# A two-layer graph network: TensorE makes the first set of count products of a slot ahead of the slot's lot

## The edit

In each slot the list of windows to count is taken first; TensorE counts the first of them ahead of the lot, and the others where all stood before, behind the lot and the projection. The lists of the other engines and all waits stay as they are.

```diff
             for n in range(PL.slots):
+                windows = list(PL.win.get(n - LEAD, ()))
+                for w in windows[:1]:
+                    count(w)
                 if n < PL.nlot:
                     sum_lot(n)
                 if 1 <= n < R + 1:
...
                     project(T - 1, 0)
                     project(T - 1, 1)
-                for w in PL.win.get(n - LEAD, ()):
+                for w in windows[1:]:
                     count(w)
                 if n in PL.turn_at:
                     turn_keys(PL.turn_at[n])
```

## The program it belongs to

```python
edge_index = jnp.stack([src, dst])
h = jnp.maximum(_layernorm(x, axis=-1), 0.0)
x = x + _L0_gnn_ref(h, L0_gnn_weight, L0_gnn_bias, edge_index, edge_type_8)
h = jnp.maximum(_layernorm(x, axis=-1), 0.0)
x = x + _L1_gnn_ref(h, edge_index, L1_gnn_W, L1_gnn_b)
...
# layer 0: h_all = einsum('ni,roi->rno', node_repr, weight)
#          messages = segment_sum(h_all[edge_types, src], dst);  messages + bias
# layer 1: out = segment_sum(norm[:, None] * h[src], dst) + b;  leaky_relu(out, 0.2)
```

## Where the time went without the edit

| what | value |
|---|---|
| time, median of three runs | 2245.27 us |
| time of the profiled execution | 2251.67 us |
| its span | 2247.6 us |
| TensorE (PE) busy | 1955.7 us (87%) |
| ScalarE (ACT) busy | 1583.8 us (70%) |
| GpSimd (POOL) busy | 1619.8 us (72%) |
| VectorE (DVE) busy | 1253.6 us (56%) |
| mean granted TensorE clock | 0.946 |

### Its profile

The page is one execution under the profiler, slowest core; times in us unless marked ns, Lnnn a source line. Parts: engine busy times, 40 slices in busy tenths (PEclk is TensorE's granted clock), DMA queues, the critical chain, the costliest instruction groups (busy, mean ns, idle before and its releaser), DMA issues.

```text
span 2247.6 us, 43956 instructions
## 1 busy us (share of the span) xinstructions
PE 1955.7 (87%) x14027; PEld 1777.1 (79%) x14027; DVE 1253.6 (56%) x3564; ACT 1583.8 (70%) x3885; POOL 1619.8 (72%) x1719
## 2 busy tenths in 40 slices
PE   1477878887888799778989999999999999999998
PEld 1466777777788788777878889899999999998887
DVE  7466667568567765856676553233332333544458
ACT  6646777677777777767787886777686776776640
POOL 2777777777777777777777677777777777777716
PEclk8779999999999999989999999999999999999899
DMA  9534556556566655565566567665556565665658
GB/s 296 161 117 142 151 158 184 152 150 195 164 180 181 192 167 153 167 180 153 163 218 191 151 206 220 192 179 168 154 161 171 147 171 152 165 158 139 159 103 113
DMA packets 366984, 377.93 MB, mean 168 GB/s; under 512 B 238627, under 2 KB 288036, under 8 KB 366628
## 3 DMA queue, kind: packets, MB, share of 16 engines
q0 software_dynamic: 85312, 221.42, 35.7%
q1 hardware_dynamic: 236772, 110.05, 18.1%
q10 hardware_dynamic: 44672, 43.64, 5.9%
HBM read 299.78 MB, written 75.19 MB: 167 GB/s over the span
## 4 chain that ended last, share of the span: by engine, by line
PE 61%; ACT 10%; POOL 9%; issue 7%; DVE 6%; DMA 3%; ACTq 1%; DVEq 0%; SPq 0%; POOLq 0%
PE ps_slot L1669 21%; PE ps_proj L1685 14%; PE ps_slot L1731 13%; PE ps_aux L1731 9%; POOL rows_f L1131 8%; PE ps_slot L1699 3%; ACT gap_f L1375 3%; ACT staged_f L1310 3%; ACT wide_f L1368 2%; DMA rows_f<-table,idxT 2%; DMA abuf_f<-counts_d 1%; DVE hots_f L1559 1%; ACT onehot_f L1383 1%; DVE hots_f L1556 1%; DVE acc_f L1599 1%
## 5 line engine op out<-in xcount | busy, mean ns | idle before, releaser
L1131 POOL DMA_INDIRECT rows_f<-table,idxT x1612 | 1533.0, 951 | 508.3 <-issue 472.8
L1669 PE MATMUL ps_slot<-onehot_f,rows_f 128*128 128x128 f32 x6448 | 870.5, 288 | 126.2 <-DMA rows_f<-table,idxT 114.0
L1669 PEld LDWEIGHTS ps_slot<-onehot_f,rows_f 128*128 128x128 f32 x6448 | 825.6, 201 | 156.5 <-DMA rows_f<-table,idxT 127.3
L1375 ACT ACTIVATE gap_f<-iota,keyT 128x128 bf16<-128x128 bf16 x1614 | 527.2, 394 | 70.7 <-ACT staged_f L1310 49.4
L1310 ACT ACTIVATE staged_f<-ps_slot 128x392 uint8<-128x392 f32 x784 | 332.9, 493 | 158.5 <-PE ps_slot L1699 158.4
L1556 DVE TENSOR_TENSOR hots_f<-ps_slot,keys_f 128x392 bf16<-128x392 bf16 x784 | 277.9, 354 | 281.1 <-PE ps_slot L1699 280.5
L1383 ACT ACTIVATE onehot_f<-gap_f 128x384 f32<-128x384 bf16 x538 | 277.1, 515 | 128.4 <-PE ps_slot L1669 128.2
L1685 PE MATMUL ps_proj<-w0t,acc_f 128*128 128x256 f32 x1568 | 359.8, 384 | 2.3 <-DVE acc_f L1461 2.3
L1461 DVE TENSOR_TENSOR acc_f<-ps_slot,acc_f 128x256 f32 x538 | 227.5, 423 | 184.8 <-PE ps_slot L1669 121.7
L1368 ACT ACTIVATE wide_f<-abuf_f 128x512 fp32r<-128x512 uint8 (+1 forms) x477 | 256.8, 596 | 100.4 <-DMA abuf_f<-counts_d 43.6
L1685 PEld LDWEIGHTS ps_proj<-w0t,acc_f 128*128 128x128 f32 x1568 | 295.3, 193 | 38.9 <-DVE acc_f L1461 2.6
(11 more groups left out here) (164 smaller groups left out, 862.9 us busy)
## 6 DMA issues: line engine op xcount, KB each, us to landing
rows_f<-table,idxT POOLq DMA_INDIRECT x1612
abuf_f<-counts_d SPq DMA_DIRECT2D x57, 320.0 KB
stash_f<-table SPq DMA_DIRECT2D x14, 1280.0 KB, 9.0
table<-hs_f SPq DMA_DIRECT2D x48, 256.0 KB
xt_f<-in_x_dram SPq DMA_DIRECT2D x48, 128.0 KB
out_dram<-xt_f SPq DMA_DIRECT2D x48, 128.0 KB
xres<-in_x_dram SPq DMA_DIRECT2D x9, 640.0 KB, 14.1
table<-xres SPq DMA_DIRECT2D x9, 640.0 KB, 6.1
```

Source lines behind the costliest of these rows:

```text
L1131: eng.indirect_dma_start(rows0[:, k, c, :], None, V["table0"], bass.IndirectOffsetOnAxis(ap=idxT[:, n * LOT + c:n * LOT + c + 1], axis=0)) ...
L1375: last = eng.activation(gap[:, n % 2, c, :], iota[:, :], ACT.Abs, scale=-1.0, bias=V["key"][:, n * LOT + c:n * LOT + c + 1])
L1669: last = eng.matmul(o[:, b * W:(b + 1) * W], rows0[:, k, c, b * P:(b + 1) * P], onehot[:, n % HOTS, c, :], start=(c == 0), stop=(c == chun ...
```

## Measured

Change in run time: +1.6%.

The changed kernel took 2284.35 us (median of 8 runs, 2278.76 to 2287.72), beside 2247.96 us for the kernel before (8 runs, 2242.45 to 2252.86). The ratio is 1.0161, with a 95% interval of 1.0145 to 1.0177: slower by 36 us, where 4 us was forecast.

A forecast was written before the change was run, and what follows sets the result against it. GpSimd's gathers, one every 1.25 us, were taken to bound most of the kernel, and TensorE from 1340 us on. 10 us lost between 1000 and 1340 us, less about 6 us given back, made 4 us slower: 2249 us, range 2234 to 2265.

The forecast's parts named there:

- the price: Count stage: a first set after a slot of three needs that slot's first set evicted, its wait now ahead of the lot.
- the lost cover: Ahead of the lot: until now the lot covered 1.4 us of a late ScalarE; now the wait comes first.
- one late event in four of some 200 slots: Count stage: how often ScalarE's eviction was taken to come late, giving 25 us of TensorE before absorption.
- about 0.5 us worse: Net cost to TensorE of each late eviction in the count stage, by the prediction's sum.
- 1.4 us earlier: Per late eviction: the deadline moves ahead of the lot, so ScalarE must be done 1.4 us sooner.
- 0.42 us for the earlier set: Per late eviction: ScalarE can evict one set under the lot and so is some 0.42 us earlier.
- 0.5 us for freer later sets: Per late eviction: later sets no longer follow evictions at 0.42 us instead of 0.18 us, 0.5 us back.
- where the loss isn't absorbed: Only between 1000 and 1340 us: some 20 late events give 10 us; elsewhere TensorE's row waits, 40.9 us, absorb them.
- the give-back: Between 1000 and 1340 us: smoother ScalarE and VectorE return about 6 us of the 10 us lost.
- a loss reaches the end through GpSimd: GpSimd issues a gather every 1.25 us, waiting only where TensorE falls a whole ring of seven lots behind.
- Busy all the time: TensorE from 1340 us on, so what the count stage loses or gains reaches the end.
- The strongest other way (2235 us): Earlier first set prevents half the late evictions; about 10 us of GpSimd's waits go: 2235 us; chance of faster 0.33.

## Review

### Why the prediction was wrong

The main cause, stated outright: a count set is four products that fill one of three PSUM banks, which ScalarE evicts. The wait of a slot's first count set for the eviction of its bank now stands ahead of the lot (the twelve products, about 1.4 us, that sum gathered rows), so the lot no longer covers a late ScalarE. With that wait (and the one for the copied keys) put ahead of the lot and no product moved, the kernel took 2294.59 us against 2243.9 us, a ratio of 1.0225; with the eviction wait alone and the turned keys left out, 1.0173. Both orders are harsher than the changed kernel's: they leave no lot between the filling of a bank and the wait for it, where the kernels before and after both have one.

- **Right: what the price is and where it lies.** The prediction named the three count banks, the slots after a slot of three windows (where the bank was last filled in the slot just before), and the lost cover. With the first set ahead of the lot only in slots whose bank was counted in the slot before (and those of turned keys), the kernel took 2294.37 us, a ratio of 1.0213; only in the others, 2242.29 us, 0.9993. The direction was right too.
- **Wrong, and the term that failed first: "one late event in four of some 200 slots", at "about 0.5 us worse", 25 us in all.** Some 50 events is about the number of waits that showed already, 48. In the traces the eviction waits of TensorE went from 48 to 105, and their sum from 61.7 to 156.4 us: 94.7 us more, not 25 us. Most of the growth is at sets that waited for no eviction before: 69 of them, for 70.5 us. Their lateness had been hidden, and the trace of the kernel before shows it. There, at 160 of the 190 first sets that follow a slot of three (the turned keys left out), the eviction ended over 0.1 us after TensorE was done with all work ahead of the lot, and at 100 over 0.5 us after; only 34 of the 190 showed a wait for it. (The longest wait was 6.0 us there, not the 3.73 us of the one that was read.) At those 190 sets the waits grew by 98.6 us, 0.5 us each on the mean. That is the price foreseen for a late event, but met by an average over all of them; it confirms nothing of how the 0.5 us was made up (1.4 us earlier, less 0.42 us for the earlier set, less 0.5 us for freer later sets).
- **Wrong: where the loss isn't absorbed.** The prediction set 40.9 us of row waits between 300 and 1250 us against the new waits, and let the loss through only from 1000 to 1340 us, where GpSimd waited already: 10 us. But the row waits lie early: 68.4 us between 140 and 600 us, 6.9 us between 600 and 1000 us. In the early stretch they did absorb a part: they fell by 31.1 us while the eviction waits rose by 50.8 us. From 600 us on TensorE ran behind the gathers with the ring of seven lots as its reserve. Counted in the traces between 600 and 700 us, 3.6 lots on the mean were gathered or being gathered and not yet summed before the change (5.8 at most). After it there were 5.9, and all seven at times. The new waits used the reserve up: GpSimd's waits for lots rose from 2.6 to 34.0 us in those 400 us, and in all from 35.6 to 72.5 us. The last gather came 33.2 us later, and the span ended 31.3 us later.
- **Missed: the copied keys.** Ahead of seven sets, each the first of its slot, the bank holds keys that TensorE has transposed and ScalarE must copy out first. Those waits went from 7.5 to 17.9 us. By the two kernels with waits alone ahead of the lot (1.0225 with the key waits, 1.0173 without) they are worth some half a per cent; the intervals of the two, 1.0203 to 1.0248 and 1.0154 to 1.0192, lie close, so the size is rough.
- **Right in kind, off in size: the give-back.** ScalarE and VectorE were to be smoother by 6 us. In the changed kernel they wait for counts longer than before (187.4 us against 158.4 us, 306.8 us against 280.5 us), since TensorE is later. Against waits alone ahead of the lot, though, moving the products as well took the ratio from 1.0225 to 1.0161, about 14 us. The waits ahead of the lot, with nothing moved, cost some 50 us, where the prediction had 10 us.
- **What held: a loss reaches the end through GpSimd.** GpSimd issues a gather every 1.25 us unless the ring is full (160 in 200 us), and the prediction let only its waits for lots make the kernel longer. Over the profiled runs of all seven kernels the span follows these waits: 25.4, 28.4, 35.6, 72.5, 81.1, 83.8 and 85.2 us go with spans of 2240.7, 2243.8, 2247.6, 2278.9, 2290.5, 2291.2 and 2291.9 us. "Busy all the time" from 1340 us on was not quite so: in the kernel before TensorE was busy for all of 1340 to 1900 us, but for 193.12 of the next 200 us.
- **The strongest other way (2235 us)** needed half of the late events to go. In the changed kernel 12 of the 48 sets that had waited no longer did, and 69 others began to. Moving only the first sets that follow a slot of two windows took the eviction waits from 61.7 to 50.8 us, and the time to 0.9993 of that before.

The Trainium skill, in "Perfetto Trace Analysis", section "Identifying the Most-Contended Engine", says that the busy share of matmuls is not a good measure of how near TensorE is to its peak. This case's trace bears that out as far as it goes: with the same products, busy time fell from 1955.7 to 1940.7 us while the kernel grew slower (the mean granted clock rose from 0.946 to 0.951, which may be a part of it). What told the story was whom the gathers waited for. The same page of the Trainium skill, in the part on matmuls of "Optimizing Tensor Performance", advises to rotate independent groups through PSUM banks so that the eviction of one overlaps the products of the next. The kernel does that with three banks in both orders, and at each of the 190 sets after a slot of three, one lot lies between two uses of the bank in both. The trace agrees with this where ScalarE comes in time. Where it comes late from other work of its own (TensorE waited 4.28 us while it did normalised rows, three widenings and a lot's one-hots), the place of the wait, ahead of a lot or behind it, counts as well as the number of banks.

### What to carry to other kernels

Before moving a piece of work earlier in an in-order engine's list, list what it waits for and what independent work stood ahead of that wait: such work is cover for a late release, and the move takes it away from every wait that it had hidden. Count those hidden cases too, which no row of waits shows: take from the trace when each release comes, and set it against the new deadline. Here, of 190 such waits, 34 showed, and 160 of the releases came behind the new deadline. And look at slack stretch by stretch: the idle time of one stretch absorbs nothing in the next, and a ring that looks full of reserve can be used up by a small steady loss.

### What the runs showed of the hardware

In the longest waits TensorE's clock fell. Stretches of the kernel after, around a wait of 4.28 us for an eviction (start:end, length, busy time of TensorE, of its weight loads, of VectorE, ScalarE and GpSimd, granted clock, DMA share, GB/s):

```profile
738.00:740.00 2.00, 1.85 (x22) 1.71 (x20) 1.82 (x9) 1.59 (x4) 1.70 (x2) 1.00 0.41 109
740.00:744.00 4.00, 0.00 (x0) 0.00 (x0) 3.30 (x11) 3.50 (x10) 3.01 (x4) 0.83 0.84 241
744.00:747.00 3.00, 2.87 (x16) 2.90 (x17) 0.69 (x2) 3.00 (x9) 2.16 (x3) 0.50 0.95 317
747.00:750.00 3.00, 3.00 (x25) 2.94 (x25) 1.89 (x6) 2.77 (x5) 2.39 (x3) 0.58 1.02 330
750.00:756.00 6.00, 5.63 (x50) 4.92 (x50) 4.18 (x11) 5.11 (x15) 4.48 (x6) 1.00 0.87 262
```

After 4.28 us without a product the granted clock was 0.50, its lower level of 1.2 GHz, and the lot took 2.90 us where others take 1.57 us; from 750 to 756 us it was 1.00 again. The Trainium skill, in "TensorE: Matmul & The Clock Gate", section "Part 1: The HAM clock gate", describes this as a default of a throttled clock that activity releases, and the trace agrees. It is not the cause of the loss: the kernel before had the same drop behind its wait of 3.73 us, and over the count stage the granted clock was 0.93 in both kernels. Before:

```profile
725.00:729.00 4.00, 3.42 (x24) 3.29 (x24) 1.89 (x6) 4.00 (x12) 3.08 (x4) 0.57 0.89 281
...
150.00:1330.00 1180.00, 996.25 (x8243) 906.11 (x8242) 780.75 (x2465) 892.60 (x2257) 881.51 (x928) 0.93 0.58 170
```

and after:

```profile
150.00:1363.00 1213.00, 988.00 (x8244) 899.13 (x8242) 783.47 (x2465) 895.39 (x2258) 881.15 (x928) 0.93 0.56 166
```
